# Maxima of the last attention in three PSUM banks, two tiles and one tile per VectorE instruction in turn, heads interleaved on TensorE, and an earlier first maximum in cross attention

## The chip, the cores and the metric

The kernel runs on the 8 cores of one Trainium2 chip. Each core computes 128 of the 1024 tokens and needs nothing from the others. The metric is the device time of the slowest core in microseconds.

## The reference

Two blocks in a row, in fp32, on 1024 tokens of width 128 with a context of 6404 rows, 16 heads of 8 features:

```python
def mha(q, k, v):                       # H = 16, d = 8
    scores = jnp.einsum('bqhd,bkhd->bhqk', qh, kh) / jnp.sqrt(d)
    attn = jax.nn.softmax(scores, axis=-1)
    out = jnp.einsum('bhqk,bkhd->bqhd', attn, vh)

# block 0
h = layer_norm(x) * (1 + scale_msa) + shift_msa
q, k, v = split(h @ qkv_w + qkv_b)
x = x + (mha(q, k, v) @ self_o_w + self_o_b) * gate_msa           # "own": 1024 keys
q = layer_norm(x, norm2_g, norm2_b) @ q_w + q_b
k, v = split(context @ kv_w + kv_b)
x = x + mha(q, k, v) @ cross_o_w + cross_o_b                      # "cross": 6404 keys
h = layer_norm(x) * (1 + scale_mlp) + shift_mlp
x = x + (gelu(h @ mlp_w1 + mlp_b1) @ mlp_w2 + mlp_b2) * gate_mlp
# block 1
q = ada_ln(x, t_vec) @ Wq + bq
k, v = split(ada_ln(context, t_vec) @ Wkv + bkv)
x = x + mha(q, k, v) @ Wp + bp                                    # "last": 6404 keys
```

## The kernel before

Each core attends three times: OWN (1024 keys), CROSS and LAST (6404 keys). Heads go in pairs, 8 pairs for each attention. Keys and queries are split into three bf16 parts, and a half (head) of a pair occupies 51 rows of the array, half 0 from row 0, half 1 from row 64. For pairs 0 and 1 of CROSS and LAST the maxima use padded queries of 128 rows.

For a pair the kernel first needs the maximum of each query's scores. These are the "events" of class Attention: TensorE multiplies the queries with a chunk of 512 keys (L1015; the last chunk has 260), VectorE reduces the tile to its maximum (L779). There are 13 chunks and 2 halves, so 26 tiles a pair. After the last, VectorE reduces the partial maxima to neg_max (L787), splits it into three bf16 parts in four steps (cut_maxima, L798, L800, L803, L805), and the event "turn" transposes them on TensorE (L995) and puts them into the queries (L772, L773), so that later scores come out with the maximum already subtracted. Pair 0 has no attention beside it, and takes two chunks (1024 columns) in an instruction.

The second pass goes by batches g of four tiles of 128 keys, 13 batches a pair (104 in all; OWN has 2 a pair): scores (L1031, 8 matmuls: 4 tiles by 2 halves) into banks S_BANK 0 to 3, the exponential on ScalarE (L595, 128x1024), sum_values (L1047, 8 matmuls from 4 tiles in fp32) into O_BANK 6, copied out once a pair (L600). Every second pair, "finish" transposes the sums (L1058) into X_BANK 7 and VectorE adds them up (L813, L816).

PSUM's banks 4 and 5 (M_BANK) hold the tiles of the maxima in turn: event e uses bank 4 + e % 2 and waits for VectorE's reduction of event e - 2. Engines work in the written order, and PE's in attend() is, for batch g: one event, the scores of batch g + 1, further events up to one less than events_upto(g), the work beside (BESIDE), the remaining events, sum_values of batch g. events_upto(g) keeps the maxima up to 8 events (AHEAD) ahead of what the next pair needs, so that a batch has about two events, and three in pair 1 where the lead is built up.

BESIDE in OWN and CROSS holds the key and value products for later attentions (turn_rows L933, project_keys L951, project_values L961) on PE, with row statistics (L686), statistics (L696, L699) and xh (L708) on VectorE; in LAST it holds only "finish". GpSimd splits the keys in OWN (L490, L492, L494).

SyncE writes the split keys to DRAM (k_dram) and loads them pair by pair (load_pair, L387). For the first four pairs of CROSS the first CUT = 10 chunks are loaded as soon as they are stored (semaphore cut_loaded), the rest once all are stored (pair_loaded). The first event of each pair waits for both. It also waits for the queries, which ScalarE places (L582, L584).

## Time and profile before

| | us |
|---|---|
| median of 3 runs | 512.39 (511.3 to 515.17) |
| the profiled execution | 514.07 |
| its span, core 6 | 512.2 |
| spans of the eight cores | 502.3 to 512.2 |
| PE busy, share | 422.5, 82% |
| VectorE busy, share | 385.6, 75% |
| ScalarE busy, share | 303.8, 59% |

A line of the profile names engine, line of the kernel, operation, output and inputs, how often, how long one takes, and the idle time before it with what ended it. Matmuls are pipelined, so the time between the starts of two groups says more than their durations; on VectorE, too, an instruction ends a little after the next has begun.

### The profile page before, as it was taken

The numbers are of one execution on the slowest core, as the hardware profiler recorded it, in microseconds if no ns is written. First come the engines' busy times: TensorE is split into PE (matmuls) and PEld (weight loads), VectorE is DVE, ScalarE is ACT, GpSimd is POOL, SyncE is SP. The second block draws the span as 40 slices with busy tenths as digits, with TensorE's granted clock in tenths as the row PEclk, the third lists the DMA queues.
The fourth block names the chain that finished last, engine by engine and source line by source line (L and its number), as shares of the span: only waits on it lengthen the run. The fifth ranks groups of instructions, "written<-read, shape, count | busy, mean of one in ns | idle before, by whom it ended". The sixth has DMA issues, their size and how long they took to land.

```text
span 512.2 us, 11224 instructions; the slowest of 8 cores (502.3 to 512.2 us)
## 1 busy us (share of the span) xinstructions
PE 422.5 (82%) x4541; PEld 201.9 (39%) x4550; DVE 385.6 (75%) x905; ACT 303.8 (59%) x385; POOL 98.7 (19%) x144
## 2 busy tenths in 40 slices
PE   6566199846789989999999989454999999999895
PEld 5354044423323444444444433321234444444432
DVE  5758569737899988899899850358799999999800
ACT  1346056633446767777677789231367677677674
POOL 4922045540400233321232221000000000000000
PEclk9868589976889999999999999668799999999988
DMA  8179923993303517727211003993024642600000
GB/s 226 47 197 246 191 66 101 181 198 74 106 1 70 102 33 118 141 60 136 65 52 43 32 32 65 140 149 50 2 37 63 97 65 35 97 2 3 1 1 6
DMA packets 16683, 42.69 MB, mean 83 GB/s; under 512 B 3756, under 2 KB 10032, under 8 KB 14944
## 3 DMA queue, kind: packets, MB, share of 16 engines
q1 hardware_dynamic: 15224, 37.06, 37.8%
q0 software_dynamic: 1408, 4.92, 3.7%
q8 instruction: 36, 0.59, 0.5%
q14 instruction: 15, 0.12, 0.1%
HBM read 31.28 MB, written 10.69 MB: 82 GB/s over the span
## 4 chain that ended last, share of the span: by engine, by line
PE 50%; DVE 31%; DMA 8%; issue 5%; ACT 4%; SPq 2%; POOL 0%; POOLq 0%; ACTq 0%
DVE max_part L779 19%; PE ps L1047 17%; PE ps L1015 14%; PE ps L1031 9%; PE ps L951 4%; DMA keys<-own_k_parts 3%; ACT probs L595 3%; DMA cross_k_parts<-kp 2%; DVE xh L708 2%; DVE kp L745 2%; PE ps L961 2%; SPq L387 2%; PE ps L933 2%; DVE stats L686 1%; DVE max_parts L798 1%
## 5 line engine op out<-in xcount | busy, mean ns | idle before, releaser
L779 DVE TENSOR_REDUCE max_part<-ps 128x1 f32<-128x512 f32 (+2 forms) x422 | 279.0, 696 | 39.3 <-PE ps L1015 34.8
L595 ACT ACTIVATE probs<-ps 128x1024 f32<-128x1024 f32 (+1 forms) x224 | 224.6, 1009 | 117.7 <-PE ps L1031 115.1
L1047 PE MATMUL ps<-probs,last_values 128*17 128x256 f32 x816 | 67.0, 395 | 2.0 <-ACT probs L595 1.5
L1047 PE MATMUL ps<-probs,cross_values 128*17 128x256 f32 x816 | 65.7, 387 | 1.6 <-ACT probs L595 1.5
L1015 PE MATMUL ps<-keys,cross_queries 51*128 51x512 bf16 (+1 forms) x156 | 56.8, 378 | 4.0 <-DVE max_part L779 3.2
L1015 PE MATMUL ps<-keys,last_queries 51*128 51x512 bf16 (+1 forms) x156 | 56.8, 378 | 1.4 <-DVE max_part L779 1.3
L1031 PE MATMUL ps<-last_queries,keys 51*128 51x128 bf16 x816 | 56.5, 223 | 1.5 <-issue 0.7
L1031 PE MATMUL ps<-cross_queries,keys 51*128 51x128 bf16 x816 | 55.9, 220 | 1.0 <-DVE max_part L779 0.5
L1015 PE MATMUL ps<-keys,padded_queries 128*128 128x512 bf16 (+1 forms) x95 | 36.4, 438 | 15.4 <-DVE max_part L779 8.3
L1031 PEld LDWEIGHTS ps<-last_queries,keys 51*128 51x128 bf16 x816 | 37.0, 96 | 12.5 <-issue 9.4
L1031 PEld LDWEIGHTS ps<-cross_queries,keys 51*128 51x128 bf16 x816 | 36.7, 95 | 11.4 <-issue 8.9
L466 POOL TENSOR_TENSOR rstd<-mv,minus_half 128x4 f32<-128x4 f32 (+2 forms) x19 | 17.3, 914 | 123.4 <-DVE mv L699 123.4
L490 POOL TENSOR_TENSOR kr<-kf,kp 128x512 f32<-128x512 f32 (+1 forms) x19 | 21.0, 1106 | 86.1 <-ACT kp L547 86.1
L813 DVE TENSOR_REDUCE num<-ps 128x16 f32<-128x64 f32 x24 | 4.2, 214 | 43.9 <-PE ps L1058 43.8
L539 ACT ACTIVATE kf<-ps,cols 128x512 f32<-128x512 f32 (+1 forms) x28 | 18.9, 674 | 27.8 <-PE ps L951 18.0
L1015 PEld LDWEIGHTS ps<-keys,cross_queries 51*128 51x128 bf16 x156 | 14.4, 92 | 50.1 <-DVE max_part L779 30.6
L1015 PEld LDWEIGHTS ps<-keys,last_queries 51*128 51x128 bf16 x156 | 14.4, 93 | 39.9 <-DVE max_part L779 33.0
L1015 PEld LDWEIGHTS ps<-keys,padded_queries 128*128 128x128 bf16 x104 | 9.2, 102 | 41.1 <-DVE max_part L779 31.6
L708 DVE TENSOR_SCALAR xh<-nat,mv,rstd 128x128 f32<-128x128 f32 (+1 forms) x59 | 24.5, 438 | 0.1
L1047 PEld LDWEIGHTS ps<-probs,last_values 128*17 128x17 f32 x816 | 13.9, 96 | 23.6 <-issue 17.1
L1015 PE MATMUL ps<-keys,own_queries 51*128 51x512 bf16 x32 | 12.7, 462 | 12.5 <-issue 5.0
L1047 PEld LDWEIGHTS ps<-probs,cross_values 128*17 128x17 f32 x816 | 14.0, 95 | 22.8 <-issue 13.6
(130 smaller groups left out, 453.6 us busy)
## 6 DMA issues: line engine op xcount, KB each, us to landing
keys<-last_k_parts SPq DMA_DIRECT2D x48, 200.1 KB, 8.4
keys<-cross_k_parts SPq DMA_DIRECT2D x24, 200.1 KB, 7.2
cross_k_parts<-kp POOLq DMA_DIRECT2D x12, 384.0 KB, 12.4
last_k_parts<-kp SPq DMA_DIRECT2D x12, 384.0 KB, 3.8
keys<-cross_k_parts SPq DMA_DIRECT2D x24, 160.0 KB, 11.4
nat<-in_ctx SPq DMA_DIRECT2D x12, 256.0 KB, 2.9
keys<-own_k_parts SPq DMA_DIRECT2D x48, 32.0 KB, 3.8
last_values<-in_ctx_t SPq DMA_DIRECT2D x1, 1024.0 KB, 7.1
```

Source lines behind the costliest of these rows:

```text
L387: sp.dma_start(ring[n % SLOTS][first:first + 2 * DH, into], rows[s * DH:(s + 2) * DH, h, cols]).then_inc(sem(loaded), 16)
L466: nc.gpsimd.tensor_tensor(rstd[:, slot, 0:tiles], mv[:, slot, 0:tiles, 1], minus_half[:, 0:tiles], ALU.pow).then_inc(sem("roots"), 1)
L490: nc.gpsimd.tensor_tensor(kr[:, i, r], kf[:, i, r], parts(0), ALU.subtract).then_inc(sem("pool_split"), 1)
L539: nc.scalar.activation(kf[:, c.index % 2, 0:c.rows], ps[:, banks(c)[1], 0:c.rows], ACT.Identity, bias=KEYS[c.at.name][1])
L595: nc.scalar.activation(probs[:, g % 2, :, 0:n, :].rearrange("p s t q -> p s (t q)"), src, ACT.Exp, scale=SCALE).then_inc(sem(f"{at.name}_e ...
L708: return nc.vector.tensor_scalar(target, source, mv[0:r, slot, t, 0:1], rstd[0:r, slot, t:t + 1], ALU.subtract, ALU.mult)
L745: link(nc.vector.tensor_copy(parts(1), r))
L779: nc.vector.tensor_reduce(max_part[:, p % 2, half, k:k + 1], src.rearrange("p b n -> p (b n)"), AX_X, ALU.max).then_inc(sem(f"{at.name}_ma ...
L951: nc.tensor.matmul(ps[:, banks(c)[1], 0:c.rows], KEYS[c.at.name][0], source(c)[:, 0:c.rows], start=True, stop=True).then_inc(sem("keyed"), 1)
L1015: last = nc.tensor.matmul(ps[:, bank + k, 0:width], q, ring[n % SLOTS][rows, at.ring_at + c0:at.ring_at + c0 + width], start=True, stop=True)
L1031: last = nc.tensor.matmul(ps[:, S_BANK + 2 * (g % 2) + half, n * P:(n + 1) * P], keys[rows_of(half), at.ring_at + t * P:at.ring_at + (t + ...
L1047: last = nc.tensor.matmul(ps[32 * n:32 * n + VW, O_BANK, 0:2 * P], values[at.name][:, t, p, :], probs[:, g % 2, :, n, :], start=(t < TILES ...
```

## The change

1. In LAST the events from turn 0 on are laid out by by_three_banks: instructions of two tiles and of one tile in turn. Two-tile ones use banks 4 and 5, one-tile ones (and "turn", "finish") bank 6; sum_values moves to bank 7. Tiles go by chunk with the two halves next to each other, and the short chunk 12 comes at place 4 from pair 2 on. "finish" becomes an event.
2. PE waits before the first tile of an event for the last earlier event that held one of its banks.
3. PE's order within a batch: in LAST, and in CROSS where the next event is a chunk, a tile of one half, then the four score matmuls of the other half, then a tile of that half, then the four of the first. In OWN, and otherwise in CROSS, events that came between scores and BESIDE now come after BESIDE.
4. In CROSS the first event of pairs 0 to 3 waits for cut_loaded only; pair_loaded is awaited at chunk 10.
5. VectorE: partial maxima lie as (chunk, half); the cuts of LAST come two and two; the two casts of cut_maxima become reductions over one element.

```diff
+    def by_three_banks(self, p):
+        turn = ("turn", p - 1, None, None)
+        if p == PAIRS:
+            return [turn]
+        order = list(range(self.chunks))
+        if p > 1:
+            order.insert(NARROW_AT, order.pop())
+        items = [(c, half) for c in order for half in range(2)]
+        take = lambda *sizes: [("chunk", p, *zip(*(items.pop(0) for _ in range(n)))) for n in sizes]
+        if p == 1:
+            return [turn] + take(*[2, 1] * 8, 1, 1)
+        if p % 2 == 0:
+            return take(2, 1, 2) + [turn] + take(*[2, 1] * 7)
+        return take(2, 1, 2) + [turn] + take(2, 1, 2, 1, 2) + [("finish", p // 2 - 1, None, None)] + take(*[2, 1] * 3, 1, 1, 1, 1)
...
     def maximum_bank(self, e):
         n = len(self.events[e][2] or [0])
+        if self.name == "last" and e >= self.turn_at[0]:
+            return M_BANK + 2 * ((e - self.turn_at[0]) % 2 == 0), n
         return (S_BANK + 2 * (e % 2) if n > 1 else M_BANK + e % 2), n
...
+    def held_before(self, e):
+        bank, n = self.maximum_bank(e)
+        used = lambda d: self.maximum_bank(d)
+        return max([d for d in range(e) if used(d)[0] < bank + n and bank < used(d)[0] + used(d)[1]], default=None)
...
+        def sum_bank(at):
+            return X_BANK if at is LAST else O_BANK
+
+        def end_bank(at):
+            return O_BANK if at is LAST else X_BANK
...  VectorE, event
+                if type(half) is tuple:
+                    nc.vector.tensor_reduce(max_part[:, p % 2, k:k + n], src, AX_X, ALU.max
+                                            ).then_inc(sem(f"{at.name}_max_free"), 1)
+                else:
+                    nc.vector.tensor_reduce(max_part[:, p % 2, k:k + 1], src.rearrange("p b n -> p (b n)"), AX_X, ALU.max
+                                            ).then_inc(sem(f"{at.name}_max_free"), 1)
+                if p >= 2 and k < 4 and at is not OWN:
+                    for j in (k, k + 1) if at is LAST and k < 3 else [k] if at is CROSS else []:
+                        cut_maxima(at, p - 1, j)
...  VectorE, cut_maxima
-                    nc.vector.tensor_copy(parts(0), neg_max[:, :]).then_inc(sem(f"{at.name}_max_cut"), 1)
+                    nc.vector.tensor_reduce(parts(0), neg_max[:, :].unsqueeze(2), AX_X, ALU.max).then_inc(sem(f"{at.name}_max_cut"), 1)
...
-                    nc.vector.tensor_copy(parts(1), max_rest[:, :]).then_inc(sem(f"{at.name}_max_cut"), 1)
+                    nc.vector.tensor_reduce(parts(1), max_rest[:, :].unsqueeze(2), AX_X, ALU.max).then_inc(sem(f"{at.name}_max_cut"), 1)
...  PE
+            def begin_event(at, e):
+                what, p, _, _ = at.events[e]
+                held = at.held_before(e)
+                if held is not None and at.events[held][0] == "finish":
+                    pe.wait_ge(sem(f"{at.name}_finished"), at.events[held][1] + 1)
+                elif held is not None:
+                    pe.wait_ge(sem(f"{at.name}_max_free"), at.maxima_upto(held))
...
+                    if at is CROSS and p < SLOTS:
+                        pe.wait_ge(sem(f"cut_loaded{p}"), 16 * 6)
+                    else:
+                        pe.wait_ge(sem(f"pair_loaded{n % SLOTS}"), 16 * 6 * (n // SLOTS + 1))
...
+            def event_part(at, e, k):
...
+                if k == 0:
+                    begin_event(at, e)
+                n = PAIRS * at.index + p
+                if at is CROSS and what == "chunk" and p < SLOTS and parts[k] == (CUT // CHUNK, 0):
+                    pe.wait_ge(sem(f"pair_loaded{n % SLOTS}"), 16 * 6 * (n // SLOTS + 1))
...
+                for g in range(at.batches if at is LAST else 0):
+                    upto = at.parts_upto(g)
+                    if g + 1 < at.batches:
+                        begin_scores(at, g + 1)
+                        first = next_half(upto)
+                        if first is not None:
+                            part()
+                        first = first or 0
+                        half_scores(at, g + 1, 1 - first)
+                        if next_half(upto) == 1 - first:
+                            part()
+                        half_scores(at, g + 1, first).then_inc(sem(f"{at.name}_scored"), 1)
+                    while issued < upto:
+                        part()
+                    sum_values(at, g)
+                for g in range(at.batches if at is not LAST else 0):
+                    if at is CROSS and g + 1 < at.batches and done < at.events_upto(g) and at.events[done][0] == "chunk" and (
+                            (g + 1) % at.per_pair or at.turn_at[(g + 1) // at.per_pair] < done):
+                        begin_scores(at, g + 1)
+                        first = at.events[done][3]
+                        events(done + 1)
+                        half_scores(at, g + 1, 1 - first)
+                        if done < at.events_upto(g) and at.events[done][0] == "chunk" and at.events[done][3] != first:
+                            events(done + 1)
+                        half_scores(at, g + 1, first).then_inc(sem(f"{at.name}_scored"), 1)
+                    else:
+                        events(min(done + 1, at.events_upto(g)))
+                        if g + 1 < at.batches:
+                            scores(at, g + 1)
```

Below, "5b" is the tile of chunk 5 and half 1, "5a" that of half 0.

## Rows read from the trace of the kernel before

**Rows 1.** Spans and granted clocks, the two dies.
```profile
die 0 (median of its cores): 506.5 us, clock 0.921
die 1 (median of its cores): 505.0 us, clock 0.925
```

**Rows 2.** Stretches: stretch, length, busy us of each engine, granted clock, DMA.
```profile
354.00:360.00 6.00, 3.00 (x24) 1.23 (x24) 3.67 (x11) 2.05 (x2) 0.00 (x0) 0.63 0.00 0
...
414.00:432.00 18.00, 17.77 (x242) 8.13 (x239) 16.96 (x36) 13.62 (x15) 0.00 (x0) 1.00 0.48 70
...
486.00:507.00 21.00, 17.91 (x270) 6.61 (x270) 0.84 (x5) 16.13 (x19) 0.00 (x0) 0.92 0.01 2
```

**Rows 3.** Order of time, VectorE, neg_max: start, us, engine, line, operation.
```profile
158.01 0.18 DVE L787 TENSOR_REDUCE neg_max<-max_part 128x2 f32<-128x26 f32 x1
298.47 0.18 DVE L787 TENSOR_REDUCE neg_max<-max_part 128x2 f32<-128x26 f32 x1
377.46 0.18 DVE L787 TENSOR_REDUCE neg_max<-max_part 128x2 f32<-128x26 f32 x1
485.49 0.18 DVE L787 TENSOR_REDUCE neg_max<-max_part 128x2 f32<-128x26 f32 x1
```

**Rows 4.** Order of time, last attention, VectorE and PE, pair 3.
```profile
421.24 0.39 PE L1015 MATMUL ps<-keys,last_queries 51*128 51x512 bf16 x1
421.66 2.48 DVE L779 TENSOR_REDUCE max_part<-ps 128x1 f32<-128x512 f32 x4 [0.16 <-PE ps L1015]
421.88 0.62 PE L1047 MATMUL ps<-probs,last_values 128*17 128x256 f32 x8
423.01 0.39 PE L1015 MATMUL ps<-keys,last_queries 51*128 51x512 bf16 x1
423.32 0.63 PE L1047 MATMUL ps<-probs,last_values 128*17 128x256 f32 x8
423.88 0.39 PE L1015 MATMUL ps<-keys,last_queries 51*128 51x512 bf16 x1
424.31 2.48 DVE L779 TENSOR_REDUCE max_part<-ps 128x1 f32<-128x512 f32 x4 [0.16 <-PE ps L1015]
```

**Rows 5.** Order of time, last attention, pair 0.
```profile
343.40 11.07 DVE L779 TENSOR_REDUCE max_part<-ps 128x1 f32<-128x1024 f32 x11
344.67 0.61 PE L1015 MATMUL ps<-keys,padded_queries 128*128 128x512 bf16 x2 [0.53 <-DVE max_part L779]
345.80 0.61 PE L1015 MATMUL ps<-keys,padded_queries 128*128 128x512 bf16 x2 [0.52 <-DVE max_part L779]
```

**Rows 6.** Order of time, last attention, PE, pair 1.
```profile
368.01 0.63 PE L1047 MATMUL ps<-probs,last_values 128*17 128x256 f32 x8
...
372.11 0.63 PE L1047 MATMUL ps<-probs,last_values 128*17 128x256 f32 x8
```

**Rows 7.** Order of time: first tile of cross, and of the last attention.
```profile
116.12 0.28 ACT L584 ACTIVATE cross_queries<-ps 128x128 bf16<-128x128 f32 x1
119.92 1.48 PE L1015 MATMUL ps<-keys,padded_queries 128*128 128x512 bf16 x3 [4.46 <-DMA keys<-cross_k_parts]
...
338.32 0.28 ACT L584 ACTIVATE last_queries<-ps 128x128 bf16<-128x128 f32 x1
339.12 1.48 PE L1015 MATMUL ps<-keys,padded_queries 128*128 128x512 bf16 x3 [1.40 <-ACT last_queries L584]
```

**Rows 8.** DMA issues from 89.5 to 91.1 us: KB each, us to landing.
```profile
keys<-cross_k_parts SPq DMA_DIRECT2D x4, 160.0 KB, 5.9
```

**Rows 9.** The chain of waits in cross: start, us, what.
```profile
201.68 1.09 PE ps L961 x8
...
209.56 1.05 PE ps L951 x2
```

**Rows 10.** Groups of VectorE's instructions from 57 to 110 us (own).
```profile
L798 DVE CAST max_parts<-neg_max 128x2 bf16<-128x2 f32 x7 | 3.0, 429 | 0.2
```

**Rows 11.** The chain of waits at the last attention's start, low clock.
```profile
363.10 0.99 PE ps L1047 x8
```

More of the change, by code:

```diff
@@ L109, in __init__ @@
             turn = [("turn", p - 1, None, None)] if p else []
[L110 removed]
+            self.events += self.by_three_banks(p) if name == "last" and p else chunks[:behind] + turn + chunks[behind:]
         self.turn_at = [self.events.index(("turn", p, None, None)) for p in range(PAIRS)]
@@ L1010, in event @@
-                for k, c in enumerate(chunks):
-                    c0, width = c * CHUNK, at.chunk_width(c)
-                    rows, q = rows_of(half), queries[at.name][rows_of(half), p, :]
-                    if at is not OWN and p < PADDED:
-                        rows, q = slice(0, P), padded[:, p, half * P:(half + 1) * P]
-                    last = nc.tensor.matmul(ps[:, bank + k, 0:width], q,
-                                            ring[n % SLOTS][rows, at.ring_at + c0:at.ring_at + c0 + width],
-                                            start=True, stop=True)
@@ L1018, in event @@
-                last.then_inc(sem(f"{at.name}_max_scored"), 1)
-            def scores(at, g):
-                p = g // at.per_pair
+                c, half = parts[k]
+                c0, width = c * CHUNK, at.chunk_width(c)
+                rows, q = rows_of(half), queries[at.name][rows_of(half), p, :]
+                if at is not OWN and p < PADDED:
+                    rows, q = slice(0, P), padded[:, p, half * P:(half + 1) * P]
+                product = nc.tensor.matmul(ps[:, bank + k, 0:width], q,
+                                           ring[n % SLOTS][rows, at.ring_at + c0:at.ring_at + c0 + width],
+                                           start=True, stop=True)
```

148 lines of the change are left out of this document (97 added, 51 removed).

## The prediction

> **What bounds the kernel now.** I read the two dies' clocks and spans first [rows 1]: they are about the same, so core 6, the slowest (512.2), can stand for all. Then the table of stretches [rows 2]: up to 302 us both TensorE and VectorE are nearly full (cross), a gap of token work follows, and from 360 us the last attention runs with TensorE busy 17.8 and VectorE 17.0 of 18 us. Neither column alone says which engine sets the pace, because the two wait for each other. The distance between two writings of neg_max does: in the last attention it is (485.49 - 377.46) / 6 = 18.0 us for a pair of heads, 1.385 for a batch, and in cross (298.47 - 158.01) / 6 = 23.4 us [rows 3].
>
> The last attention's inner rhythm is read from both engines' order of time [rows 4]. VectorE takes 4 score tiles and idles 0.16: starts at 421.66, 424.31 and 426.95, so 2.65 us for two batches. TensorE does, in each batch, a maximum tile (L1015), eight score products (L1031), a second maximum tile, and the value sums (L1047). Six durations come out of these rows:
> - a reduction of 512 columns occupies VectorE 0.597 us (four in 2.48, whose last ends 0.69 after its start);
> - from its start to the tile that was waiting for its bank: 0.69 + 0.07 = 0.76 (the sixth row: the tile at 423.01 waited for a reduction that began at 422.26);
> - from a tile's start to its reduction 0.43 (423.88 to 424.31);
> - from the second tile to the sums 0.31 (423.01 to 423.32);
> - from the sums to the next tile 0.56 (423.32 to 423.88);
> - for the 1024-wide reductions of pair 0 [rows 5]: 1.13 of VectorE, and 1.21 + 0.06 = 1.27 from start to release (TensorE goes on at 344.67, the reduction began at 343.40).
>
> These close a loop, since a tile may enter a bank only when the tile two before it is reduced: second tile, 0.31, sums, 0.56, first tile of the next batch, 0.43, its reduction 0.597, the second tile's reduction with its release 0.76, second tile of the batch after. Together 2.66 us for two batches, and the trace has 2.65. So the pace is set neither by TensorE's work nor by VectorE's (4 x 0.597 = 2.39), but by a ring of two banks with the sums in between. That is the view by which I cost the change.
>
> **The last attention under the change.** VectorE's work falls a little: a pair of heads has 24 tiles of 512 and two of 260 columns, in 26 instructions before and 17 or 18 after. The fixed part of one is 0.597 - (1.13 - 0.597) = 0.064 us, so 8 or 9 fewer are 0.5 to 0.6 us a pair. Cuts 0 and 1, and 2 and 3, now follow each other directly: a dependent small one costs 0.20 (the cuts behind pair 0's neg_max begin at 354.71, 354.91, 355.11 in the order of time) where it had a reduction beside it before, so some 0.25 comes back. The gain in work is 0.3 us a pair.
>
> The ring is what counts. Every two-tile instruction reads banks 4 and 5, every one-tile instruction bank 6. So the first tile of each two-tile group waits until the two-tile reduction before it is done, 1.27 after its start. What follows depends on how two tiles for each batch fall on groups of 2, 1, 2, 1. Written out, pair 2 goes: 5b to bank 6, 6a to bank 4, sums; 6b to bank 5, 7a to 6, sums; 7b to 4, 8a to 5, sums; and again. One group of two lies across the sums, the next within a batch.
> - Across: release 1.27, first tile to sums 0.31, sums 0.56, second tile to reduction 0.43: 2.57 from one two-tile reduction to the next, in which VectorE has 1.13 + 0.597 = 1.73 to do.
> - Within: release 1.27, second tile some 0.24 behind the first (eight L1031 and two L1015 pass in 0.64 where nothing waits, 421.24 to 421.88 in [rows 4]; four products of the other half beside one tile, about a third of it, is my choice; the bounds 0.20 and 0.32 move it little), 0.43: 1.94.
>
> Three batches thus take 4.51 instead of 3.98 us: 1.50 each against 1.325. Behind a first tile that waits stand half of the next batch's scores, so its exponential, and the sums. Written out, that exponential begins 1.7 us after the two-tile reduction and ends at 2.7, just as its own sums are due (2.69), so it adds nothing; if it came 0.2 later, a group would cost 0.2 more. ScalarE doesn't bind otherwise: an exponential takes it 1.02 of the batch's 1.50 (in the last 21 us it is busy 16.1, [rows 2]). Interleaving the heads gives nothing here, since the score products are in neither loop.
>
> A whole pair: groups (0a,0b), (2b,3a), (6a,6b), (9a,9b) lie across, 4 x 2.57; (7b,8a) and (10b,11a) within, 2 x 1.94; (1b,2a) waits for VectorE with four cuts, 2.33; the 260-wide group about 1.8, and (4b,5a) behind it 1.6. Sum 19.9, against 18.0. With "finish" in the ring (pairs 3, 5, 7) some groups give way to single tiles that alternate between banks 4 and 6; written out the same way that is 19.8. Pairs 2 to 7: 6 x 1.9 = +11.4. Pair 1 takes three tiles per batch and its batches last 2.05 now (L1047 at 368.01 and, two batches later, 372.11, [rows 6]); all its groups but the first lie across, 2.57: 8.7 batches x 0.52 = +4.5. The last attention: **+16 us**. Its bounds: if the work of VectorE were all that counts, 16.7 (the 17.0 busy of [rows 2], less 0.3), or 16.4 if the trailing ends that busy counts double are left out, against 18.0, so up to -10 over six pairs; if every group lay across, 2.57 for each of 8.7 groups, 22.3, so +26.
>
> Moving sums to bank 7 and finishes to bank 6 costs nothing by itself: the finish's 0.66 and VectorE's 0.5 lie inside the waits above. If that cover were gone, three finishes would cost 3.5 together.
>
> **The start of cross.** On core 6 the queries are placed by 116.40 and TensorE stands until the last keys land, 119.92 [rows 7]. The first 10 chunks' loads were issued from 88.5 us and land in a median of 5.9 us [rows 8], far earlier. In the last attention the first tile starts 0.52 after L584's end (338.60 to 339.12, [rows 7]); here that is 116.92, so **-3.0 us**. VectorE's eight xh end by 117.3 in the order of time, ahead of the first reduction at about 117.6, so they don't take its place. The part of the load that is still needed is wanted at chunk 10, ten reductions of 1.13 later, and is there. Bounds over the cores: this wait, in each core's own list of waits, is 3.0 (core 3) to 5.5 (core 4), of which up to 1.5 comes before the queries are there; -2 to -4.
>
> **Heads interleaved in cross.** Here TensorE has a transpose, key product or value product in three of eight batches, 0.60, 1.05 and 1.09 (the latter two in [rows 9]), and VectorE has xh and statistics, about 2.65 over eight batches. Before, the extra product stands between first and second tile (with the eight score products, 0.57); after, both tiles lead, 0.24 apart, and it comes behind. I write both out by the six durations above, the extra VectorE work being 0.5, 0.5, 0.2, 0.2, 0.55, 0, 0.3, 0.4 in the eight batches. First tiles start before at 0, 1.44, 3.97, 5.41, 7.45, 8.89, 11.38, 12.82, 14.26, and after at 0, 1.37, 3.82, 5.01, 7.08, 8.27, 10.79, 11.98, 13.5. The trace has 23.4 / 13 x 8 = 14.4 with what comes once a pair, so the working is sound to about 2%. A saving of 0.76 in eight batches for 91 batches is 8.6; as some batches already overlap as shown (0.64 in [rows 4]), I take **-6**. Bounds: VectorE's own work, 13 of 14.4, would be -13; if the tiles that come in one burst starve VectorE during the extra products, 0 to +2.
>
> **Own attention and the casts.** One tile moves behind the key and value products (L951, 1.05 in [rows 9]); up to 1 us in a few batches, bounds 0 to +3. The two casts become reductions: in own they take 429 and 342 ns in the mean of seven (L798 in [rows 10]), against 164 and 161 for the other two steps, and they end as GpSimd's key parts do. Up to 7 x (0.26 + 0.17) = 3 us could go. I take 0 for both together.
> The Trainium skill ("SBUF — State Buffer", Who interferes with whom) says that casts in a two-port mode and two-input instructions both block against GpSimd, reductions never. By that rule L800 and L805, with two inputs in SBUF, inherit the wait, and the 3 us would not be had.
>
> **Sum.** The profiled execution took 514.07, its span 512.2, so 1.9 lie around it. 514.07 + 16 - 3 - 6 + 0 = 521.1. That execution is 1.7 above the median of 512.39, so on the median: **519.5**.
>
> **The rivals.**
> 1. The ring doesn't bind and three banks keep VectorE fed (the faster side). For it: VectorE would have 3 tiles of buffer instead of 2, and fewer fixed costs. The last attention would take -10, with -3 and -6: 493 to 500 on the median. It decides at the two-tile start: if the distance is under 1.94 on average, this is it. Against it: the loop reproduces 2.65 to 0.01, and its parts are only re-ordered. The Trainium skill ("VectorE: DVE Perf Modes", The TRN2 errata) has it that a large tile pays the fixed latency once and many small ones each; the trace agrees in sign (0.064 each), which is 0.5 us a pair. Chance 0.15.
> 2. Cross takes all that VectorE's work leaves (-13), or the last attention loses less since some groups slide: +11 - 3 - 13 to +16 - 3 - 13. For it: TensorE is over 94% busy in cross. Time 507 to 512. Chance 0.13.
> 3. The clock. TensorE has 0.24 + 0.31 + 0.56 = 1.11 to do in a batch of 1.50 and waits for the rest, and between 354 and 360, where it worked 3.0 of 6 us, its mean granted clock was 0.63 [rows 2]; sums then take 0.99 instead of 0.56 [rows 11]. Each group across would cost some 0.6 more: 4 x 6 x 0.6 = +14, 530 to 534. Against it: in the tail (486 to 507) it works in gaps too and the clock is 0.92. Chance 0.10.
> 4. The forecast, 514 to 525: chance 0.62.
>
> **How the numbers follow.** About 1% (5.1 us) is what a measurement of this kernel can tell from none. Faster by over 1% (under 507.3): all of rival 1 and 0.05 of rival 2, 0.20. Slower (over 517.5): rival 3 and 0.47 of the forecast's 0.62, which reaches below 517.5 where cross gains near 10: 0.57. The rest, 0.23, within 1%. The range 507 to 528 leaves out rival 1 and part of rival 3. The likeliest case's own range is 514 to 525.
>
> **What would show it.** In the profile after: neg_max 19 to 20.5 us apart in the last attention (16.5 to 17.5 speaks for rival 1); two-tile reductions 2.57 and 1.94 apart in turn, VectorE idle 0.7 to 0.8 before each one that lies across the sums, put down to the tile's matmul; TensorE waiting for that reduction before the first tile; the first cross reduction about 3 us nearer to L584; neg_max in cross 22 to 23 us apart; L798 near 0.16, and L800 and L805 longer in own. The prediction is wrong if the groups across the sums are not slower than those within, or if cross's pace falls by more than 1.5 us a pair.

## The result, and the profile after

The changed kernel takes **548.4 us** (median of 4 runs, 547.8 to 549.3), the kernel before 511.9 beside it (510.7 to 515.2): a ratio of **1.070**, 95% interval 1.066 to 1.074. Forecast were 519.5 and a range of 507 to 528. Slower was right; 29 us were missed. In some executions, whatever the kernel, the cores of one die are granted a lower clock than the others and take longer; ratios leave those executions out.

First the cores, the slowest of which is core 0 (span and mean granted clock):

```profile
core 0: 547.5 us, clock 0.849
...
die 0 (median of its cores): 541.4 us, clock 0.864
die 1 (median of its cores): 544.4 us, clock 0.866
```

The dies' clock was 0.921 and 0.925 [rows 1]; it has fallen on both dies alike, so it belongs to the program. Where it fell is in VectorE's order of time, neg_max alone, on core 0 (the first line of each attention closes pair 0, the second pair 1):

```profile
135.37 0.17 DVE L863 TENSOR_REDUCE neg_max<-max_part 128x2 f32<-128x14 f32 x1
169.13 0.18 DVE L863 TENSOR_REDUCE neg_max<-max_part 128x2 f32<-128x26 f32 x1
...
365.06 0.17 DVE L863 TENSOR_REDUCE neg_max<-max_part 128x2 f32<-128x14 f32 x1
398.54 0.18 DVE L863 TENSOR_REDUCE neg_max<-max_part 128x2 f32<-128x26 f32 x1
...
520.54 0.18 DVE L863 TENSOR_REDUCE neg_max<-max_part 128x2 f32<-128x26 f32 x1
```

In the last attention pairs 2 to 7 stand (520.54 - 398.54) / 6 = 20.33 apart against 18.0 [rows 3]: the forecast of 19.9 was near. But pair 1 takes 398.54 - 365.06 = 33.5, and 33.8 in cross, where both took 21.5 to 23 before on all cores. The other cores have 33.4 to 33.5 in the last attention and 32.1 to 33.4 in cross, except core 1, which has 23.9 in cross (more on it below). The stretches of these two phases, and one of pairs 2 to 7 (stretch, length, busy us of each engine, granted clock, DMA):

```profile
140.00:170.00 30.00, 30.00 (x166) 9.47 (x165) 18.68 (x38) 8.60 (x10) 1.02 (x1) 0.50 0.03 9
...
368.00:398.00 30.00, 29.76 (x155) 9.34 (x155) 15.01 (x17) 8.86 (x9) 0.00 (x0) 0.50 0.00 1
400.00:430.00 30.00, 23.96 (x342) 11.24 (x342) 24.20 (x39) 19.46 (x22) 0.00 (x0) 1.00 0.51 75
```

TensorE is busy all the time in the first two and was granted 0.50, the lower of its levels, 1.2 of 2.4 GHz. TensorE's order of time, core 0, says what it is busy with in pair 1 of the last attention:

```profile
381.58 0.61 PE L1112 MATMUL ps<-keys,padded_queries 128*128 128x512 bf16 x1
382.12 1.06 PE L1154 MATMUL ps<-probs,last_values 128*17 128x256 f32 x8
383.11 0.61 PE L1112 MATMUL ps<-keys,padded_queries 128*128 128x512 bf16 x1
383.65 0.60 PE L1134 MATMUL ps<-last_queries,keys 51*128 51x128 bf16 x4
384.19 0.61 PE L1112 MATMUL ps<-keys,padded_queries 128*128 128x512 bf16 x1
```

A batch is three padded tiles at 0.54 from start to start, twice four score products of one half at 0.54, and the sums at 0.99: 3.69 us, nine times 33.2. TensorE waits for nothing here; its own work at the low clock sets the pace.

In pairs 2 to 7 of the last attention VectorE's order of time shows the ring as forecast, and TensorE's shows its first tile waiting for the two-tile reduction that began at 430.87 (the sums follow at 432.48, the second tile at 433.04):

```profile
430.87 1.82 DVE L850 TENSOR_REDUCE max_part<-ps 128x2 f32<-128x1024 f32 x2 [0.45 <-PE ps L1112]
433.46 1.82 DVE L850 TENSOR_REDUCE max_part<-ps 128x2 f32<-128x1024 f32 x2 [0.77 <-PE ps L1112]
435.48 1.82 DVE L850 TENSOR_REDUCE max_part<-ps 128x2 f32<-128x1024 f32 x2 [0.20 <-PE ps L1112]
```
```profile
432.15 0.39 PE L1112 MATMUL ps<-keys,last_queries 51*128 51x512 bf16 x1 [0.43 <-DVE max_part L850]
```

Two-tile groups are 2.59 and 2.02 apart in turn (forecast 2.57 and 1.94), with 0.77 idle before the one across the sums, where the kernel before idled 0.16 [rows 4].

The start of cross: core 0 places its queries by 118.06 and the first padded tile starts at 118.31; in the kernel before, on core 6, these were 116.40 and 119.92 [rows 7].

```profile
117.78 0.28 ACT L651 ACTIVATE cross_queries<-ps 128x128 bf16<-128x128 f32 x1
```
```profile
118.31 1.87 PE L1112 MATMUL ps<-keys,padded_queries 128*128 128x512 bf16 x4 [1.20 <-ACT cross_queries L651]
```

The casts: groups of VectorE's instructions from 57 to 110 us, core 0.

```profile
L881 DVE TENSOR_TENSOR max_parts<-max_rest,max_parts 128x2 bf16<-128x2 f32 x6 | 4.4, 731 | 0.2
L876 DVE TENSOR_TENSOR max_rest<-neg_max,max_parts 128x2 f32<-128x2 f32 x6 | 1.7, 278 | 0.2
L874 DVE TENSOR_REDUCE max_parts<-neg_max 128x2 bf16<-128x2 f32 x6 | 1.0, 160 | 0.2
L879 DVE TENSOR_REDUCE max_parts<-max_rest 128x2 bf16<-128x2 f32 x6 | 1.0, 160 | 0.2
```

The reductions take 0.16 where the casts took 0.43 [rows 10] and 0.34, and the two-input steps behind them 0.28 and 0.73 where they took 0.16. For 0.45 saved a pair, 0.68 came on: the wait went to them.

**The accounts**, in the means of the eight cores:

| | before | after | difference |
|---|---|---|---|
| own attention ends (transpose of its heads) | 102.6 | 106.4 | +3.8 |
| cross: placed queries to first tile | 3.34 | 0.34 | -3.0 |
| cross: pair 1 | 22.1 | 32.0 | +9.8 |
| cross: pairs 2 to 7 | 140.4 | 139.9 | -0.6 |
| last attention: pair 1 | 22.6 | 33.5 | +10.9 |
| last attention: pairs 2 to 7 | 108.0 | 122.5 | +14.5 |
| all the rest | | | +0.9 |

Together +36.3; the medians 548.4 and 511.9 differ by 36.5.

### The profile page after: what moved, and what is told of

It reads as the page before. It is cut to its first block, busy times and chain, and to the rows that moved or that the text cites. A ratio compares the mean times of both kernels' runs of the same rounds, so it can differ in the third digit from the quotient of the medians.

```text
span 547.5 us, 11302 instructions; the slowest of 8 cores (536.6 to 547.5 us)
## 1 busy us (share of the span) xinstructions
PE 447.4 (82%) x4550; PEld 212.5 (39%) x4550; DVE 375.4 (69%) x846; ACT 303.8 (55%) x385; POOL 99.0 (18%) x144
## 4 chain that ended last, share of the span: by engine, by line
PE 49%; DVE 33%; ACT 7%; issue 6%; POOL 3%; DMA 1%; SPq 0%; POOLq 0%; ACTq 0%; DVEq 0%
DVE max_part L853 15%; PE ps L1112 15%; PE ps L1154 13%; PE ps L1134 10%; DVE max_part L850 8%; ACT probs L662 5%; PE ps L1028 4%; PE ps L1038 3%; POOL keys L546 2%; DVE xh L775 2%; DMA w<-in_w 1%; PE ps L1010 1%; PE ps L1165 1%; DVE max_parts L881 1%; DVE kp L813 1%
## 5 line engine op out<-in xcount | busy, mean ns | idle before, releaser
L853 DVE TENSOR_REDUCE max_part<-ps 128x1 f32<-128x512 f32 (+2 forms) x240 | 165.9, 721 | 44.6 <-PE ps L1112 43.4
L850 DVE TENSOR_REDUCE max_part<-ps 128x1 f32<-128x512 f32 (+3 forms) x123 | 107.9, 913 | 39.1 <-PE ps L1112 38.4
L1154 PE MATMUL ps<-probs,last_values 128*17 128x256 f32 x816 | 69.9, 410 | 2.5 <-ACT probs L662 1.4
L1154 PE MATMUL ps<-probs,cross_values 128*17 128x256 f32 x816 | 70.3, 412 | 1.6 <-ACT probs L662 1.5
L1134 PE MATMUL ps<-cross_queries,keys 51*128 51x128 bf16 x816 | 70.8, 230 | 0.0
L1112 PE MATMUL ps<-keys,last_queries 51*128 51x512 bf16 (+1 forms) x156 | 51.7, 375 | 22.7 <-ACT probs L662 11.7
L1134 PE MATMUL ps<-last_queries,keys 51*128 51x128 bf16 x816 | 66.1, 229 | 0.5 <-DVE last_queries L843 0.5
L1112 PE MATMUL ps<-keys,padded_queries 128*128 128x512 bf16 (+1 forms) x104 | 48.6, 522 | 7.2 <-DVE max_part L853 4.6
L1134 PEld LDWEIGHTS ps<-cross_queries,keys 51*128 51x128 bf16 x816 | 42.9, 98 | 15.7 <-issue 14.3
L1134 PEld LDWEIGHTS ps<-last_queries,keys 51*128 51x128 bf16 x816 | 41.6, 98 | 18.1 <-issue 17.4
L533 POOL TENSOR_TENSOR rstd<-mv,minus_half 128x4 f32<-128x4 f32 (+2 forms) x19 | 17.2, 910 | 134.8 <-DVE mv L766 134.8
L1112 PEld LDWEIGHTS ps<-keys,last_queries 51*128 51x128 bf16 x156 | 14.6, 94 | 59.7 <-ACT probs L662 23.7
L606 ACT ACTIVATE kf<-ps,cols 128x512 f32<-128x512 f32 (+1 forms) x28 | 18.9, 677 | 16.7 <-PE ps L1028 15.2
```

Of the source, the lines that this page charges most:

```text
L533: nc.gpsimd.tensor_tensor(rstd[:, slot, 0:tiles], mv[:, slot, 0:tiles, 1], minus_half[:, 0:tiles], ALU.pow).then_inc(sem("roots"), 1)
L606: nc.scalar.activation(kf[:, c.index % 2, 0:c.rows], ps[:, banks(c)[1], 0:c.rows], ACT.Identity, bias=KEYS[c.at.name][1])
L850: nc.vector.tensor_reduce(max_part[:, p % 2, k:k + n], src, AX_X, ALU.max).then_inc(sem(f"{at.name}_max_free"), 1)
L853: nc.vector.tensor_reduce(max_part[:, p % 2, k:k + 1], src.rearrange("p b n -> p (b n)"), AX_X, ALU.max).then_inc(sem(f"{at.name}_max_free ...
L1112: product = nc.tensor.matmul(ps[:, bank + k, 0:width], q, ring[n % SLOTS][rows, at.ring_at + c0:at.ring_at + c0 + width], start=True, stop ...
L1134: last = nc.tensor.matmul(ps[:, S_BANK + 2 * (g % 2) + half, n * P:(n + 1) * P], keys[rows_of(half), at.ring_at + t * P:at.ring_at + (t + ...
```

## The experiments

Times are medians; "apart" is the distance of neg_max over pairs 2 to 7. "Own" is the own attention from its first maximum to the transpose of its heads, in the mean of the cores. It has two parts: up to the maxima of its third pair it differs by up to 2.3 us between kernels whose own attention is the same, and from there to the transpose, the steadier part, by at most 1.3.

**Which interleaving keeps the clock low?** Once the changed kernel with pair 0's batches (those beside which pair 1's padded tiles are taken) alternating again, and twice the kernel before with half products put between its tiles, in pair 0's batches alone and in all the others alone.

```
+def ALTERNATE(at, g):
+    return at.name != 'own' and g < at.per_pair
...
-                        half_scores(at, g + 1, 1 - first)
-                        ...
+                        if ALTERNATE(at, g + 1):
+                            whole_scores(at, g + 1)
```
```
(the kernel before, pair 0; the other run has >= for the second <)
+                    if at is not OWN and g + 1 < at.per_pair and ...:
+                        begin_scores(at, g + 1)
+                        first = at.events[done][3]
+                        events(done + 1)
+                        half_scores(at, g + 1, 1 - first)
+                        ...
```

> The changed kernel, but the score products of pair 0's batches (which run beside pair 1's padded maxima, in cross and in the last attention) go as before: one tile, then all eight products with the halves alternating, then the rest. Theory C (the low clock): with one half's four products between padded tiles the granted clock stays at 0.5 through pair 1; with the halves alternating it rises after some us as in the kernel before, pair 1's maxima (neg_max to neg_max) fall from 33.5 us to 22 to 25 in both attentions, and the time is about 548 - 20 = 528. Rival S (only the serial order costs, the clock stays low): four products more in a row are 0.54 us a batch, 9 batches, two attentions, so 548 - 10 = 538, and the clock is still 0.5 in pair 1. Rival R (the ring of three banks is what costs in pair 1): 548, but then cross, which has two banks, would not show it.

> The kernel before, with one edit: in pair 0's batches of cross and the last attention a tile of one half, four products of the other half, the other half's tile, four products. Theory C: the clock stays at 0.5 for most of pair 1 on most cores, neg_max 28 to 33 us apart instead of 22.5, the time 512 + 20 = 532 (the last attention surely, cross on most cores). Rival S: clock as before, +5 to +10, 517 to 522. If neither, 512.

> The kernel before, with the interleaved order only from pair 1's batches on. Loop theory: the last attention's pace is the loop tile, sums, tile, two reductions and release, in which the score products don't stand, so neg_max stays 18.0 us apart there, and in cross it falls by about 0.5 (23.4 to 22.9 as the changed kernel showed); the time is 512 - 3 = 509. Rival P (TensorE's own work sets the pace in the last attention): two batches hold 16 products at about 0.05, of which half would now be hidden, neg_max 18.0 to 16.5 or less, the time about 500.

Before took 515.3 beside these three and the next.
- a1_alternate_pair0: 539.4, ratio 1.046 (1.035 to 1.056). Pair 1 of cross is back at 21.3 to 23.7, but pair 1 of the last attention takes 31.8, so the 528 expected missed.
- b1_interleave_pair0: 541.1, ratio 1.046 (1.037 to 1.055). Pair 1 takes 32.9 to 33.8 in cross on all cores and 33.1 in the last attention on seven (core 6 has 23.2), and nothing else was changed.
- b1_interleave_rest: 514.0, ratio 0.995 (0.991 to 0.999). Cross maxima 23.03 apart instead of 23.41 (on the four cores with the higher clock), the last attention 18.0 to 18.2, as before.

The stretch of cross's pair 1 in the second (core 7) and in the first (core 0):

```profile
140.00:170.00 30.00, 30.00 (x162) 9.58 (x160) 18.57 (x37) 9.22 (x9) 1.02 (x1) 0.50 0.04 14
```
```profile
140.00:164.00 24.00, 22.19 (x232) 8.28 (x235) 22.77 (x59) 14.12 (x16) 2.04 (x2) 0.98 0.23 40
...
352.00:380.00 28.00, 25.43 (x154) 6.50 (x152) 15.25 (x18) 8.11 (x8) 0.00 (x0) 0.50 0.00 1
```

So the order of the half products beside padded tiles alone costs about 11 us in each later attention, wherever the clock stays low. What it does is keep a fallen clock from rising; it does not make it fall. In the kernels with this order (the changed kernel, b1_interleave_pair0, and u1_changed_own_order_back and f2_own_order_no_late_core below) the clock falls to 0.50 at the start of pair 1 in 61 of 64 phases (eight cores, two attentions), and in 60 it stays there; on core 6 of b1_interleave_pair0 it rises again. In the other three it never falls, and pair 1 of cross then takes no longer than with alternating halves (21.3 to 23.7 in a1_alternate_pair0): 23.9 on core 1 of the changed kernel and on core 5 of u1_changed_own_order_back (both at 0.81 throughout), 21.2 on core 1 of the latter (1.00). This is its stretch:

```profile
128.00:148.00 20.00, 19.12 (x177) 7.86 (x181) 19.13 (x42) 9.64 (x10) 2.65 (x3) 1.00 0.06 20
```

At the low clock this order also makes the batch longer. Here is the batch with alternating halves, also at 0.50, in TensorE's order of time of a1_alternate_pair0, core 0:

```profile
369.07 0.61 PE L1116 MATMUL ps<-keys,padded_queries 128*128 128x512 bf16 x1
369.61 0.61 PE L1148 MATMUL ps<-last_queries,keys 51*128 51x128 bf16 x8
370.15 0.61 PE L1116 MATMUL ps<-keys,padded_queries 128*128 128x512 bf16 x1
371.00 0.61 PE L1116 MATMUL ps<-keys,padded_queries 128*128 128x512 bf16 x1 [0.24 <-DVE max_part L854]
```

Eight alternating products pass in the 0.54 us that four of one half take. In the last attention there has to be a second cause, since here the clock stays low with the halves alternating. The next run takes the groups of three banks.

**The groups across the sums.** The version above, with groups that the value sums never split:

```
+                    while upto < len(part_list) and (part_list[upto][1] or 0) > 0:
+                        upto += 1
```

> a1 with one more edit: a batch's tiles never end inside a two-tile group, so no group lies across the sums. Ring theory: every two-tile group follows the one before at 1.94 to 2.1 us instead of 2.57 and 1.94 in turn, so neg_max in the last attention from 20.3 to about 17.5 us apart, the time 528 - 6 * 2.8 - 3 (pair 1) = 508. Rival D (two-tile instructions or the shared bank are slow in themselves, or VectorE's work is the limit): neg_max stays at 19.5 to 20.3, the time 525 to 528.

518.2 (517.0 to 518.9; too few runs for a ratio), 21 us under a1_alternate_pair0. Expected were 508. Maxima 18.2 to 18.8 apart instead of 20.3, and pair 1 22.0 to 22.8 instead of 31.8: the clock rises again (core 0, pair 1 of the last attention):

```profile
342.00:352.00 10.00, 7.86 (x50) 2.05 (x50) 5.49 (x10) 3.07 (x3) 0.00 (x0) 0.53 0.00 0
352.00:364.00 12.00, 11.44 (x128) 3.89 (x124) 10.76 (x14) 6.14 (x6) 0.00 (x0) 0.96 0.01 2
```

So groups split by the sums are the second cause, and the ring's price is shown as well: 6 x 2 us over pairs 2 to 7. That whole groups would beat two banks (17.5 expected) is not what came: a pair and a single are no better than two singles.

**Own attention, banks, start, casts.** Four runs on one chip, before 515.6 beside them.

```
(o1: w1 with the own attention in its old order, the second event ahead of the work beside the batch)
-    return at.name != 'own' and g < at.per_pair
+    return at.name == 'own' or g < at.per_pair
...
+                        events(max(done, at.events_upto(g) - 1))
```
```
(r2: a1 and o1's order, and single tiles in banks 4, 5, 6)
-            return [turn] + take(*[2, 1] * 8, 1, 1)
+            return [turn] + take(*[1] * 26)
...
-            return M_BANK + 2 * ((e - self.turn_at[0]) % 2 == 0), n
+            return M_BANK + sum(d[0] != "finish" for d in self.events[self.turn_at[0]:e]) % 3, n
```
```
(g1: b1_interleave_rest and the early first maximum)
+                if at is CROSS and p < SLOTS and chunks[0] == CUT // CHUNK and half == 0:
                     pe.wait_ge(sem(f"pair_loaded{n % SLOTS}"), 16 * 6 * (n // SLOTS + 1))
```
```
(c1: the kernel before)
-                    nc.vector.tensor_copy(parts(0), neg_max[:, :])...
+                    nc.vector.tensor_reduce(parts(0), neg_max[:, :].unsqueeze(2), AX_X, ALU.max)...
```

> The changed kernel with the half products of pair 0 alternating in both later attentions and with groups of the last attention that never stand across the value sums, as in the run w1_groups_whole (518.2 us), and now with TensorE's order in the own attention as it was in the kernel before: the second event of a batch ahead of the work beside the batch, and the scores with the halves alternating; the casts stay reductions. The own attention, from its first maximum to the transpose of its heads, takes 53.7 us in the kernels with the old order and 57.4 us in those with the new one (mean of the cores). Theory A, the order costs it: 53.7 us again, and about 514.5 us in all. Theory B, the casts that became reductions cost it: 57.4 us, 518 us in all. The last attention is that of w1_groups_whole, its maxima 18.2 to 18.8 us apart.

> The changed kernel with the half products of pair 0 alternating, the old order of the own attention, and the three banks of the last attention taken by single tiles in turn (4, 5, 6, 4, ...) in place of a tile pair and a single one: every reduction is 512 wide, as before. Theory A, the ring of a pair and a single costs its 2.57 us across the value sums because a group waits for a bank that was read late, and single tiles each free their bank alone: no stall of the ring is left, the maxima of pairs 2 to 7 come at VectorE's own pace, 16.4 to 17.2 us apart against 18.0 before and 20.3 in the changed kernel, pair 1 takes about 22, and the time is 503 to 509 us. Theory B, the last attention before was paced by TensorE and not by two banks: 18.0 apart as before, and 511 to 514 us. Theory C, groups split by the sums are not what costs but the order of the half products in the batches: 20.3 apart, and 527 us.

> The kernel before with two parts of the change alone: the first cross maximum waits for the columns that are cut off the first load and not for the whole pair, and the half products are put between the halves of the scores from pair 1's batches on (pair 0's batches keep the alternating order). The own attention is that of before. Theory A: the wait of 3.3 us between the placed queries and the first padded tile goes (0.3 us in the changed kernel), the cross maxima of pairs 2 to 7 stand 23.0 us apart and not 23.4, and the time is 3.0 + 6 x 0.4 = 5.4 us below before, ratio 0.985 to 0.992. Theory B: the start comes early, but the first reductions then wait for the rest of the load, or pair 0 for something later, and only the 0.5% of the run b1_interleave_rest is left: ratio 0.995.

> The kernel before with only the two casts of the maxima's parts written as reductions over an axis of one element. Theory A: each costs what the cast did, since the wait of the first is taken from the GpSimd instruction beside which it stands, and nothing on the path moves: ratio 0.997 to 1.003, the own attention 52.6 to 54 us. Theory B: the reduction is slower or holds up the turn of the maxima in the own attention, where a pair has few chunks: up to 0.5 us for each of the eight pairs, the own attention 56 to 57.5 us, ratio 1.006 to 1.008. Theory C: they save some 0.1 us of the 0.43 of each of the later casts, 3 us in all at most: ratio 0.994.

- o1_own_order_back: 515.4, ratio 0.996 (0.990 to 1.002). Own takes 51.2 instead of 56.9; its steadier part takes 37.9 instead of 41.4. So the place of the events and the order of the halves cost it about 3.5 us, and the time fell by 3.
- r2_single_tile_banks: 503.1, ratio 0.979 (0.969 to 0.989). Maxima 16.9 to 17.2 apart, pair 1 20.0: theory A. Own, in the same order as o1, takes 53.5, and 38.0 in the steadier part.
- g1_early_cross_interleaved: 517.4, too scattered against before for a ratio. Its parts are there (placed queries to first tile 0.36, cross 23.03 apart on six cores), its time isn't. Two of its cores begin their own maxima 9 to 12 us late (58.0 and 61.1), and one of them is the slowest; the cause is found below.
- c1_casts_as_reductions: 515.4, ratio 0.992 (0.985 to 0.999), own 51.8 against 52.6. At the place itself (groups of VectorE, 57 to 110 us, core 2) the two reductions take 160 ns each and

```profile
L805 DVE TENSOR_TENSOR max_parts<-max_rest,max_parts 128x2 bf16<-128x2 f32 x6 | 2.1, 349 | 0.2
L800 DVE TENSOR_TENSOR max_rest<-neg_max,max_parts 128x2 f32<-128x2 f32 x6 | 2.1, 346 | 0.2
```

the subtractions 0.35 instead of 0.16. So of 0.45 saved 0.37 come back. The interval ends just under 1, so a small gain is possible; the casts are not what made own longer.

**Which part of own's order, and does interleaving matter in the last attention?** Before 516.4 beside these.

```
(u1: the changed kernel, own's old order alone)          return at.name == 'own'  + the early events
(t1: the changed kernel, all batches alternating)        return True
(r3: r2, the last attention alternating too)             return at.name != 'cross' or g < at.per_pair
```

> The changed kernel whole, with TensorE's order in the own attention alone put back to that of the kernel before (the last event of a batch ahead of the work beside it, halves alternating in the scores). In o1_own_order_back that order brought the own attention from 56.9 to 51.2 us (mean of the cores), but the time moved by 3 us only, from 518.2 to 515.4, and between two calls. Theory A: the order costs the changed kernel 4 to 6 us: own attention 52 to 54 us against 57.6, time 542.5 to 544.5 against 548.4, the rest (both pair 1 phases at 33, pairs 2 to 7 of the last attention 20.3 apart) unchanged. Theory B: what own gains is lost on the way to the cross attention, where the first columns now come before their loads: 548, with a wait of some us ahead of the first padded tile.

> The changed kernel with the halves alternating in every batch of every attention: the pair-and-single banks of the last attention, the early first cross maximum, the place of the events in the own attention and the reductions for casts stay. Theory A: the banks alone cost the last attention its share, so its maxima of pairs 2 to 7 stand 20.3 us apart and its pair 1 stays at the low clock, 31.8 us, as in a1_alternate_pair0; the cross attention goes back to 21.5 to 23 for pair 1 and 23.4 a pair after, and the own attention to 57 us, since it is the place of its events and not the order of the halves that costs: 541 to 543 us. Theory B: the order of the halves costs the own attention, which returns to 53: 538 us. Theory C: without the interleaving the groups across the sums don't stall: 18.3 apart and 528 us.

> r2_single_tile_banks with the interleaving of the last attention taken out: in all its batches the scores keep their halves alternating, and the tiles of the maxima come in the order of the kernel before, through three single-tile banks. Theory A, which the prediction holds (interleaving gives nothing in the last attention): maxima 16.9 to 17.2 us apart as in r2_single_tile_banks, 503 us. Theory B, the interleaving lets a maximum's product run beside half of the scores and is what makes the third bank pay: 18.0 apart, 6 x 1.0 = 6 us more, 509 us. Pair 1 of the last attention takes 20 us in either.

- t1_changed_all_alternating: 542.5, ratio 1.053 (1.046 to 1.061). Last attention 20.4 to 20.7 apart, its pair 1 31.8, cross as before (21.3 to 23.7, then 23.37 on six of the eight cores): the banks alone do the first two. Own's steadier part takes 40.9, against 41.4 to 42.7 in the three kernels with the new order whole and 37.0 to 38.0 in the five kernels with the old order and reductions for these casts: the place of the events costs about 3, and the halves one after the other cost 0.5 or somewhat more.
- r3_single_banks_alternating: 499.4, ratio 0.965 (0.954 to 0.976), maxima 16.7 to 16.9 apart. Interleaving gives nothing in the last attention (17.1 in the mean with it, 16.8 without, and 17.0 in another run without, f1_best_no_late_core).
- u1_changed_own_order_back: 549.2, ratio 1.063 (1.052 to 1.074): nothing gained although own takes 51.2. The cores say why:

```profile
core 3: 539.8 us, clock 0.870
core 4: 550.8 us, clock 0.835
```

One core is 11 us behind the next; its first own maximum comes at 59.5 us where the others have 48 to 50. The order of time of its VectorE and GpSimd shows a single instruction:

```profile
17.11 9.50 DVE L816 CAST kp<-kr 128x512 bf16<-128x512 f32 x1
```
```profile
13.94 12.24 POOL L550 MEMSET keys<- 128x408 f32 x32
```

A cast that takes 0.43 to 0.57 on other cores is held here until GpSimd's run of memsets is over. The kernel before has the same, on the core that was its slowest (core 6, 512.2):

```profile
16.42 9.76 DVE L745 CAST kp<-kr 128x512 bf16<-128x512 f32 x1
```
```profile
13.51 12.23 POOL L479 MEMSET keys<- 128x408 f32 x32
```

The same cast is held for 9.5 to 10.0 us on one core of c1_casts_as_reductions, o1_own_order_back and r2_single_tile_banks and on two of g1_early_cross_interleaved, t1_changed_all_alternating and r3_single_banks_alternating, and in all eight profiles that have it, before and u1 among them, the slowest core is one of these.

**Without the late core.** That cast as a reduction, in the kernel before (f0), in u1 (f2) and in r3 (f1), with before at 513.0 beside them:

```
-                link(nc.vector.tensor_copy(parts(1), r))
+                link(nc.vector.tensor_reduce(parts(1), r.unsqueeze(2), AX_X, ALU.max))
```

> The kernel before with only the cast in VectorE's splits of the keys (512 columns, 0.43 to 0.59 us, nine of them in the own attention's start) written as a reduction over an axis of one element. In the profiled run of before one of these casts took 9.76 us on core 6, which became the slowest core; GpSimd was writing zeros to the key ring from 13.5 to 25.7 us. Theory A: the cast waits for the end of GpSimd's run of memsets, and a reduction does not: no VectorE instruction of 9 us on any core, the first own maximum at 48 to 51 us on all eight, the slowest core near the others, and 3 to 8 us less, ratio 0.984 to 0.994. Theory B: the stretched instruction is stretched whatever its form: ratio 1.00, one core still 10 us late in some executions.

> u1_changed_own_order_back (549.2 us; the changed kernel with the old order of the own attention) with the same cast as a reduction. In its profiled run the core with a cast of 9.50 us took 550.8 us, the other seven 525.5 to 540.0. Theory A: the order of the own attention costs the changed kernel about 5 us, and one late core hid that: 540 to 544 us with no late core. Theory B: the slowest core is late for another reason: 548 to 550 us.

> r3_single_banks_alternating (499.4 us: three single-tile banks in the last attention, interleaving only in the cross attention after pair 0, early first cross maximum, old order of the own attention) with the same cast as a reduction. Theory A: no late core, the slowest core 492 to 496 us and the time 494 to 498 us, ratio 0.958 to 0.965. Theory B: as r3, 499 us.

- f0_before_no_late_core: 508.9, ratio 0.993 (0.990 to 0.997). The cores lie within 500.8 to 506.2 where they had lain within 502.3 to 512.2. On core 6 the reduction passes through the memsets, and the next cast, of the queries, is held for 5.5:

```profile
16.54 0.69 DVE L745 TENSOR_REDUCE kp<-kr 128x512 bf16<-128x512 f32 x1
...
20.29 5.53 DVE L761 CAST qp<-qr 128x128 bf16<-128x128 f32 x1
```

So the form is what exposes it, and a second cast remains, held for 5.5 to 5.8 on four cores: "no VectorE instruction of 9 us" came true, "the first own maximum at 48 to 51 on all" did not (51.7 to 53 on four cores).
- f2_own_order_no_late_core: 540.8, ratio 1.056 (1.052 to 1.060), cores 533.7 to 537.5. Against the 548.4 of the changed kernel, in whose profile no core was late, that is 7.6 us, but for two edits. Own's steadier part went from 41.4 to 37.5, and that is the order; its first part went from 16.2 to 10.8, as it also did where only the cast was changed (14.4 before, 10.9 in f0_before_no_late_core).
- f1_best_no_late_core: **493.2**, ratio 0.964 (0.961 to 0.968), 19.8 us faster than before and the fastest of all.

## Why the prediction missed

1. **The ring ("all its groups but the first lie across", 2.57 and 1.94).** Right in mechanism and size for pairs 2 to 7: 2.59 and 2.02, 20.4 (mean of the cores) against 19.9 a pair, +14.5 for +11.4. Taking the cause away gave it back (20.3 to 18.3), and single tiles, whose banks come free one by one, gave more (16.8).
2. **Pair 1 of the last attention ("8.7 batches x 0.52 = +4.5").** This term failed, it was +10.9. It took the batch of 2.05 us from [rows 6], where the clock is full, and added stalls to it. With groups split by the sums the clock does not rise at all; the batch is then 3.45 us, and 3.69 with half products between. The row on which it should have turned was already there: [rows 11], 0.99 for the sums, and 0.63 in the first stretch of [rows 2] say that pair 1 begins at the low clock; what ends that is a question to be asked of the changed order.
3. **Pair 1 of cross: no term at all**, and +9.8. This is the step that failed most. The interleaving was costed for the steady pairs only, from six durations at the full clock.
4. **Rival 3 (the clock)** named the right resource and the wrong place. It looked for it in the groups of pairs 2 to 7, where the clock is 1.00 (400 to 430), and argued by gaps; the low stretches have none, 30.00 busy of 30. A busy share near one at 0.50 is the sign here, not idleness. The Trainium skill ("TensorE: Matmul & The Clock Gate", What's actually happening) has it that sustained activity releases the throttle; by that rule the two phases would have gone back to full pace. The trace differs, and it decides: busy without a gap, and 0.50 throughout on core 0.
5. **Heads interleaved in cross ("I take -6").** The sign was right, the size was 6 x 0.4 = 2.3 (b1_interleave_rest, 23.41 to 23.03), and in the changed kernel 0.6: from pair 4 on each pair gains the same as there, but pairs 2 and 3, behind the low clock, take up to 2.2 us longer. The even working, 0.76 in eight batches, assumed that VectorE is kept fed through the extra products.
6. **The start of cross, -3.0**: 3.34 to 0.34, as forecast.
7. **Own and casts ("I take 0 for both together").** The casts give nothing here, since L876 and L881, with two inputs, take on the wait (0.45 saved, 0.68 added). The Trainium skill ("SBUF — State Buffer", Who interferes with whom) has it that an instruction with two SBUF inputs contends with a GpSimd instruction that reads SBUF; the trace agrees. But the order costs 3.5 to 4 us, above the bound of +3: it was costed by one tile, "up to 1 us in a few batches", and not as the distance of its pairs. The turns of the maxima stand 5.4 to 5.8 us apart on core 5 where the old order has 5.0 to 5.6 (f2_own_order_no_late_core), and behind the last one the clock falls. TensorE's order of time at that place, core 3 of the changed kernel:

```profile
89.11 1.16 PE L1038 MATMUL ps<-w,last_values 128*128 128x128 f32 x8
91.93 0.27 PE L1103 MATMUL ps<-ident,max_parts 128*3 128x128 bf16 x2 [1.66 <-DVE max_parts L881]
91.94 1.11 PE L1154 MATMUL ps<-probs,own_values 128*17 128x256 f32 x8
```

Behind a wait of 1.66 the same eight sums take 1.11 and not 0.64; in f2_own_order_no_late_core the wait is 0.87 and they take 0.64. The stretch from 88 to 96 us, core 3, of the changed kernel and of f2_own_order_no_late_core:

```profile
88.00:96.00 8.00, 6.14 (x58) 2.87 (x53) 5.02 (x19) 4.63 (x9) 3.95 (x5) 0.73 1.01 194
```
```profile
88.00:96.00 8.00, 6.45 (x80) 3.29 (x78) 3.59 (x18) 6.82 (x12) 6.66 (x9) 1.00 1.07 186
```

Of the 29 us missed, 9.8 are item 3, 6.4 item 2, 5.4 item 5, 3.8 item 7 and 3.1 item 1.

Rivals 1 and 2 (faster) are out: a pair and a single in three banks did not keep VectorE fed. Not tried: why interleaved halves, or groups split by the sums, keep the clock from rising. That they decide is shown, by which quantity is not.

## What to carry to other kernels

Ask of every reordered phase at which clock it begins and what in the old order made it rise: a term priced with rows at the full clock is worth nothing if the new order never gets there, and here pair 1 was 21 of 36 us. A bank that is freed for two tiles at once is a longer loop than two banks freed one by one; a third single bank gave 1.1 us a pair, where the tile pair had taken 2.4. Before comparing slowest cores, look whether one of them carries a stall of its own.

## What was not expected of the hardware

- Between padded tiles of 128 rows, four score products of one half take as long at the low clock (0.54) as eight that alternate between the halves, and that order holds a clock that has fallen to 0.50 there for 30 us with TensorE busy 30.00 of 30; with the halves alternating it rises to 0.98. Where the clock had not fallen, the same order ran at 1.00 throughout (19.12 of 20 us busy).
- A cast of VectorE can be held for a whole run of GpSimd memsets, 9.5 to 10.0 us for one of 0.43, on one core and not on the next (0.57 at the same place): on 11 of 104 cores in the 13 profiles that have this cast. As a reduction it took 0.69 beside the same memsets. In the profiled execution of the kernel before it was on the slowest core, and taking it out was worth 0.7% by itself.
- In the own attention TensorE's products run at half pace behind a wait of 1.66 us (granted clock 0.73 over those 8 us) and at full pace behind one of 0.87 (1.00).
